# Cross-attention, two layers: dense parts of the first layer in groups of three, small products before the first scores, projections ten slots apart

## The edit

In the first layer the dense parts go in groups of up to three into slot 3 of a step, less one for each small operation already there. The first key projection of layer 1 moves ahead of the first scores, with its split and its write. After the first dense parts TensorE runs 18 products of 512 columns on constant tiles into a PSUM bank that is used later. Two projections that are split into parts (`k0`, `q0`, `k1`, `q1`) have at least 10 slots between the end of one and the start of the next. The bank for an operation is chosen by which is free first. The transpose `y1` comes at least 3 slots later than before, for the last batch one slot earlier. `f1` and `f3` follow `f0` and `f2` directly. Splits on GpSimd may start in the slot behind their projection.

```diff
--- before.py
+++ after.py
@@ -84,6 +84,9 @@
 BATCH_SLOTS = BATCH_STEPS * BANKS
 L1_SLOT = L1_FIRST * UNIT_SLOTS
 PV_AT = 1
+BURST_AT, BURST = 3, 3
+WARM = 18
+SPACING = 10
 EV_AT = 2
 EVACUATE = [(STEPS * n + STEPS - 1 + LAG + 1) * BANKS + EV_AT for n in range(len(UNITS))]
 LAST_PV = EVACUATE[-1]
@@ -109,7 +112,7 @@
     for b in range(B):
         large += [(n, b) for n in ("a0", "w0", "y1", "q1", "a1", "w1", "y2", "f0", "f1", "f2", "f3", "p0", "p1")]
     large.append(("c0", 0))
-    first = [(n, 0) for n in ("k0", "q0", "v0", "v1", "v2", "v3")] + [("flag", 0)]
+    first = [(n, 0) for n in ("k0", "q0", "v0", "v1", "v2", "v3", "k1_0", "flag")]
     for op in first:
         order.append(op)
         pieces.setdefault(-1, []).extend((*op, a) for a in range(parts_of(op[0])))
@@ -122,7 +125,7 @@
         after = {"k0": lambda: [(("k1_1", b - 2), 14)] if b > 1 else [],
                  "q0": lambda: [(("q0", b - 1), 12)], "v": lambda: [(("k0", b), 0)], "k1": lambda: [(("k0", b), 0)],
                  "a0": lambda: [(("o", last[0]), 2)] + ([(("q1", b - 1), 0)] if b else []), "w0": lambda: [(("a0", b), 1)],
-                 "y1": lambda: [(("w0", b), LN_AT[2] + 2)], "q1": lambda: [(("y1", b), 1)],
+                 "y1": lambda: [(("w0", b), LN_AT[2] + (5 if b < B - 1 else 1))], "q1": lambda: [(("y1", b), 1)],
                  "a1": lambda: [(("o", last[1]), 2), (("f3", b - 1) if b else ("q1", B - 1), 0)], "w1": lambda: [(("a1", b), 1)],
                  "y2": lambda: [(("w1", b), LN_AT[0] + 3)], "f": lambda: [(("y2", b), 1)] + ([(("p1", b - 1), 0)] if b else []) + [((f"f{i}", b), 0) for i in range(int(n[1]))],
                  "p": lambda: [(("f3", b), 1)] + [((f"p{i}", b), 0) for i in range(int(n[1]))], "c0": lambda: []}
@@ -145,9 +148,14 @@
     for i, op in enumerate(first):
         bank_of[op] = i % 2
 
+    def next_bank(busy):
+        if busy is not None:
+            return 1 - bank_of[busy]
+        return last_bank if bank_free[last_bank] < bank_free[1 - last_bank] else 1 - last_bank
+
     def start(op, busy):
         nonlocal last_bank
-        bank = 1 - last_bank if busy is None else 1 - bank_of[busy]
+        bank = next_bank(busy)
         bank_of[op], last_bank = bank, bank
         order.append(op)
 
@@ -162,22 +170,25 @@
             used[other] = k + 1
             bank_free[bank_of[other]] = k + 3
 
-    k = 0
+    k, cut, held = 0, -SPACING, None
     while small or large or now:
         row = pieces.setdefault(k, [])
-        while small and small[0][0] <= k and (over or bank_free[1 - bank_of[now[0]] if now else 1 - last_bank] <= k + 2):
+        while small and small[0][0] <= k and not held and (over or bank_free[next_bank(now and now[0])] <= k + 2):
             _, n, b = small.pop(0)
             start((n, b), now and now[0])
             row.append((n, b, 0))
             finish((n, b), k)
         over = k > LAST_PV
-        credit = 1 if over else 0 if k % BANKS == PV_AT and k >= LB else 1 if k < L1_SLOT + LB else 3
+        if k < L1_SLOT + LB:
+            credit = BURST - 1 * len(row) if k % BANKS == BURST_AT else 0
+        else:
+            credit = 1 if over else 0 if k % BANKS == PV_AT else 3
         while credit > 0:
             if now is None:
-                quiet = over or not small or small[0][0] > k + 4
                 can = [(due(*op), i, op) for i, op in enumerate(large) if ready(*op) is not None and ready(*op) <= k
-                       and (quiet or op[0] not in ("f0", "f2"))]
-                if not can or bank_free[1 - last_bank] > k and not over:
+                       and held in (None, op)
+                       and (op[0][:2] not in ("k0", "q0", "k1", "q1") or k >= cut + SPACING)]
+                if not can or bank_free[next_bank(None)] > k and not over:
                     break
                 op = min(can)[2]
                 large.remove(op)
@@ -189,6 +200,9 @@
             credit -= 0 if over else 1
             if now[1] == parts_of(op[0]):
                 finish(op, k)
+                held = (f"f{int(op[0][1]) + 1}", op[1]) if op[0] in ("f0", "f2") and not over else None
+                if op[0][:2] in ("k0", "q0", "k1", "q1"):
+                    cut = k
                 now = None
                 if over:
                     break
@@ -213,7 +227,7 @@
 def split_at(i):
 
     at = SPLITS[i][0]
-    return at if at < 0 else UNIT_SLOTS * -(-at // UNIT_SLOTS)
+    return at if at < 0 else at + 1 if at % UNIT_SLOTS <= 6 else UNIT_SLOTS * -(-at // UNIT_SLOTS)
 
 
 def write_at(i):
@@ -619,11 +633,14 @@
             load(3, row, rows.to_broadcast([P, len(ROW), D]))
             load_x(0)
             load(4, wq1, Wq1.rearrange("(c p) n -> p c n", p=P))
+            for i, (at, _, _) in enumerate(SPLITS):
+                if at == -1 and i >= FIRST:
+                    write(i)
             for k in range(END + 1):
                 for n, b in ops_at(k, ("m",)):
                     max_rows(b)
-                for i in range(FIRST, len(SPLITS)):
-                    if write_at(i) == k:
+                for i, (at, _, _) in enumerate(SPLITS):
+                    if at >= 0 and write_at(i) == k:
                         write(i)
                 for b in range(1, B):
                     if read0_at(b) == k:
@@ -716,6 +733,9 @@
                 t = slice(b * QT, (b + 1) * QT)
                 pool.tensor_scalar(mk[:, t], mk[:, t], -FAR, FAR, ALU.max, ALU.min).then_inc(s_mkc, 1)
 
+            for i, (at, _, _) in enumerate(SPLITS):
+                if at == -1 and i >= FIRST:
+                    split(pool, chain, i)
             biases()
             pool.tensor_copy(identb[:], ident[:]).then_inc(s_eye, 1)
             masks()
@@ -745,8 +765,8 @@
                                        ALU.add).then_inc(s_x1r, 1)
                 for n, b in ops_at(k - LN_AT[1], ("w0",)):
                     inv_std(b, 1)
-                for i in range(FIRST, len(SPLITS)):
-                    if split_at(i) == k:
+                for i, (at, _, _) in enumerate(SPLITS):
+                    if at >= 0 and split_at(i) == k:
                         split(pool, chain, i)
                 b, at = k // (BATCH_STEPS * BANKS), k % (BATCH_STEPS * BANKS)
                 if b < B and at == (BATCH_STEPS - 2) * BANKS:
@@ -1188,6 +1208,9 @@
 
             for n, b, a in PIECES[-1]:
                 dense(n, b, a)
+            pe.wait_ge(s_dinit, 1)
+            for i in range(WARM):
+                pe.matmul(stb[0][:], ones[:, 0:P], ones[:], start=True, stop=True)
             emptied(pe, 0, "flag")
             masked = pe.value_load(flag[0:1, 0:1].bitcast(I32))
             with pe.If(masked != 0):
```

## What the kernel has to compute

```python
# layer 0
q, k, v = x @ Wq + bq, ctx @ Wk + bk, ctx @ Wv + bv      # 32 query heads, 8 key heads, width 8
attn = softmax(q k^T / sqrt(8) + mask)
x = layer_norm(attn v @ Wo + bo + x) * gamma + beta
# layer 1
q = layer_norm(x) * ln1_w + ln1_b @ q_w + q_b            # 16 heads, width 16
k, v = ctx @ k_w + k_b, ctx @ v_w + v_b
hidden = softmax(where(keymask, q k^T / sqrt(16), lowest)) v @ cproj_w + cproj_b + x
y = layer_norm(hidden) * ln2_w + ln2_b
out = hidden + gelu(y @ fc_w + fc_b) @ proj_w + proj_b
```

## The kernel as it stood

| | |
|---|---|
| median of 3 runs | 543.48 us (541.24 to 544.77) |
| profiled execution | 546.0 us, span 544.2 us |
| TensorE (PE) busy | 474.0 us, 87% of the span |
| VectorE (DVE) busy | 309.3 us, 57% |
| ScalarE (ACT) busy | 310.9 us, 57% |
| GpSimd (POOL) busy | 130.0 us, 24% |
| mean granted TensorE clock | 0.903 of full |
| chain that ended last | PE 70%, ACT 11%, DVE 6%, issue 4%, DMA 3% |

### Its profile

One profiled execution on the slowest core, in us unless ns is written; L12 is line 12 of the kernel. 1 busy time (PEld: TensorE's weight loads), 2 busy tenths in 40 slices (PEclk: granted clock), 3 DMA queues, 4 the chain that ended last, 5 costly groups with the idle time before them and its releaser, 6 DMA issues.

```text
span 544.2 us, 7392 instructions
## 1 busy us (share of the span) xinstructions
PE 474.0 (87%) x2657; PEld 204.2 (38%) x2657; DVE 309.3 (57%) x558; ACT 310.9 (57%) x586; POOL 130.0 (24%) x216
## 2 busy tenths in 40 slices
PE   5299999999988989979997999889797996898857
PEld 3123322233322323222222223445453753565745
DVE  4464468766794656867769277696753582020120
ACT  3101157777764857667756366667577467667111
POOL 5204071045250425612325020042200020010010
PEclk9755579999997989989988599999998998899979
DMA  7770463017320056700440003724302000000000
GB/s 234 214 198 20 106 142 108 8 34 153 105 80 1 2 158 189 180 26 2 119 147 21 1 2 92 214 93 125 118 2 90 12 12 0 3 11 10 20 0 20
DMA packets 35291, 41.80 MB, mean 77 GB/s; under 512 B 4016, under 2 KB 30356, under 8 KB 34164
## 3 DMA queue, kind: packets, MB, share of 16 engines
q1 hardware_dynamic: 33996, 40.54, 27.0%
q10 hardware_dynamic: 1256, 0.74, 0.4%
HBM read 25.38 MB, written 15.60 MB: 75 GB/s over the span
## 4 chain that ended last, share of the span: by engine, by line
PE 70%; ACT 11%; DVE 6%; issue 4%; DMA 3%; SPq 3%; POOL 2%; POOLq 0%; ACTq 0%; DVEq 0%
PE sc L1008 16%; PE outp L1060 9%; PE misc L1091 7%; PE misc L1171 5%; PE misc L1165 5%; PE outp L1063 5%; PE st L1034 4%; PE st L1028 4%; PE misc L1084 4%; ACT pt L901 4%; PE misc L1113 4%; PE misc L1078 3%; PE misc L1138 2%; DVE mx L785 2%; SPq L521 2%
## 5 line engine op out<-in xcount | busy, mean ns | idle before, releaser
L785 DVE TENSOR_REDUCE mx<-sc 128x1 f32<-128x512 f32 x384 | 253.1, 687 | 146.8 <-PE sc L1008 145.5
L901 ACT ACTIVATE pt<-st 128x512 f32<-128x512 f32 x256 | 149.3, 601 | 90.8 <-PE st L1028 89.5
L1008 PE MATMUL sc<-stack 48*128 48x512 bf16 (+1 forms) x320 | 123.7, 418 | 11.9 <-DMA stack<-qd 6.4
L901 ACT ACTIVATE pt<-st,kmcol 128x512 f32<-128x512 f32 x128 | 85.0, 689 | 51.2 <-PE st L1034 50.7
L1028 PE MATMUL st<-stack 51*128 51x512 bf16 x256 | 98.8, 405 | 5.8 <-ACT pt L901 5.4
L1008 PEld LDWEIGHTS sc<-stack 48*128 48x128 bf16 (+1 forms) x320 | 26.9, 95 | 128.7 <-DVE mx L785 88.0
L1060 PE MATMUL outp<-pt,vs 128*9 128x512 f32 x512 | 71.0, 627 | 0.0
L698 POOL CAST mparts<-mx 128x16 bf16<-128x16 f32 x24 | 4.8, 199 | 262.6 <-DVE mx L785 262.6
L1091 PE MATMUL misc<-cxT,wk 128*128 128x256 f32 x96 | 42.0, 535 | 5.9 <-DMA wk<-in_Wk 5.5
L1063 PE MATMUL outp<-pt,vs 128*17 128x256 f32 x512 | 36.2, 397 | 0.0
L1165 PE MATMUL misc<-fT,wmlp 128*128 128x256 f32 x128 | 33.0, 396 | 3.6 <-ACT fT L950 2.5
(11 more groups left out here) (85 smaller groups left out, 485.6 us busy)
## 6 DMA issues: line engine op xcount, KB each, us to landing
qd<-parts SPq DMA_DIRECT2D x48, 128.0 KB
kd<-parts SPq DMA_DIRECT2D x48, 128.0 KB
ks<-kd SPq DMA_DIRECT2D x4, 800.0 KB
stack<-kd SPq DMA_DIRECT2D x4, 800.0 KB
stack<-qd SPq DMA_DIRECT2D x6, 384.0 KB, 7.5
cxT<-in_ctxT SPq DMA_DIRECT2D x4, 512.0 KB, 4.5
wmlp<-in_mask SPq DMA_DIRECT2D x1, 2048.0 KB, 8.5
qs<-qd SPq DMA_DIRECT2D x4, 400.0 KB
```

Of the source, the lines that this page charges most:

```text
L785: dve.tensor_reduce(mx[:, n % 2, c:c + 1], sc[k % SR][:], AX.X, ALU.max, negate=True).then_inc(s_sr, 1)
L901: act.activation(pt[:, s % 3, j, :], stb[k % TR][:], ACT.Exp, bias=bias).then_inc(s_ex, 1)
L1008: ins = pe.matmul(sc[k % SR][:], left, right, start=True, stop=not more)
```

## Measured

New time over old: 0.9554, so faster.

The changed kernel took 521.71 us (median of 4, 517.18 to 525.53) against 544.12 us (median of 4) of the kernel before beside it: ratio 0.9554, 95% interval 0.9438 to 0.967. The profiled execution took 525.53 us, the longest of its four runs, with a span of 523.7 us; that of the kernel before took 546.0 us.

A forecast was written before the change was run, and what follows sets the result against it. The prediction took TensorE, at an uneven clock, to bound the first layer. From 543.5 us it took 10 for the first eight steps and 6 for the waits around the transpose: 527.5, say 527 us, range 512 to 541.

The forecast's parts named there:

- 10 us less in the first eight steps: First layer's start: eight steps that took 45 us get faster; 20 us less at full clock, 10 taken.
- fewer dense parts at half clock: First eight steps: their 24 or so dense parts are cut to about 16; half-clock parts cost 1.15 us each.
- 17 with the clock up and 5 without: First eight steps: 17 us less after deferred parts at full clock; only about 5 if the clock falls again.
- priced the 18 products at half clock: Before the first scores: 18 products at 0.43 us take 7.7 us and delay the scores by about 1 us.
- Groups between scores should be neutral.: First layer: during 1.9 us of dense parts VectorE still reduces three full banks, so grouping should be neutral.
- The waits around 169 and 296 us: Second layer's first normalisation makes TensorE wait and the clock fall; worth some 8 and 4 us, 6 counted.
- The way to the other side: First layer: warm-up fails, three parts in a row starve ScalarE's banks, new half-clock stretches: 552 us; slower 0.08.

## Review

### Why the prediction of 527 us held, and where its reasons failed

In this part a unit is the stretch of 16 row maxima of VectorE (one of the 24 units of heads), from the start of its first maximum to that of the next unit; the tail is what follows the last maximum's start. The clock is TensorE's granted clock.

**Main cause.** The time falls by 22 us because the dense parts of the first layer go in groups of three into slot 3 of a step, instead of one per slot. With the groups alone put into the kernel before, it took 517.27 us against 544.73 us beside it, ratio 0.9578; the complete change took 521.71 us, ratio 0.9554; and the complete change with one part per slot again took 541.14 us, ratio 0.9988 with an interval that includes 1. What only the groups bring is the early return of the clock behind the start. In the trace with the groups alone TensorE left half clock at 37 us, fell back from 44 to 47 us, and then kept full clock for over 100 us; in the kernel before it left half clock at 74 us. Units 0 and 1 took 26.2 us instead of 42.5. Units 8 and 16 were 6.7 and 7.3 us shorter there as well, but these two also become short without groups (14.1 and 17.0 us in the complete change with one part per slot, against 21.8 and 23.8 before). That kernel was still no faster than the one before, as its units 0 and 1 took 38.5 us and its unit 11 and tail were 9.8 us longer.

**How much of it lies in the start.** I predicted 10 us less in the first eight steps, and they gave 10.4: units 0 and 1 took 28.7 us instead of 42.5, from a start 3.5 us later. The size was right by luck, the reason was not. I had given it to the 18 warm-up products and to fewer dense parts at half clock, and the 10 was a middle between 17 with the clock up and 5 without. I had priced the 18 products at half clock, 7.7 us ending near 28.3 us; they ran at full clock, 0.22 us each, and ended at 24.3 us. The scores begin at 30.5 us, and the clock falls in between; without the warm-up the kernel took 520.65 us, the same. Fewer parts (15 instead of 22 in the first 32 slots) aren't it either: groups alone have 19 there, and its two units took 26.2 us. What the runs showed in its place is that the clock comes back, to stay for 80 us at least, 17 to 27 us behind the first maximum in all six traced kernels with groups in the first 32 slots, and 46 to 49 us behind it in all three with single parts. With single parts in the changed kernel unit 1 ran wholly at a granted clock of 0.50 and took 25.0 us, against 0.70 and 16.0 us with groups. With groups in the first 32 slots and single parts behind them the kernel took 528.56 us, 12.6 less than with single parts everywhere.

**"Groups between scores should be neutral."** This is the step that failed. I had counted only whether VectorE and ScalarE would starve, at equal TensorE cost per part. Groups are worth 19.4 us (541.14 less 521.71): 12.6 in the first eight steps, the rest behind them, where the clock and small waits aren't told apart. Why grouped parts bring the clock back earlier isn't settled. At half clock a part costs 0.95 us in a group and 1.15 between scores, which alone is 0.2 us a part.

**The waits around 169 and 296 us.** I predicted 6 us from the later place of the transpose, which was to let the normalisation and ScalarE finish before TensorE comes to it. Units 8 and 16 gave 8.5 and 7.8 us, 16 together, so the term was mis-sized, and the wait that it named was not the one in front of either fall of the clock. At 169 us it was a wait of 2.2 us of a turn of outputs for the PSUM bank of the query projection before it, which ScalarE had still to empty; the wait for the normalisation, 1.2 us, lay 10 us earlier. At 296 us it was a wait of 1.4 us for a maximum, while VectorE was busy for 3.96 of 4 us, the statistics of the normalisation among its work. The later transpose alone in the kernel before made it slower, 568.71 us, with unit 16 still at 24.1 us: the wait for the maximum was still there, a turn of outputs now waited 2.1 us for the bank in this unit, the clock fell, and it stayed at 0.50 for 41 us. In the changed kernel with one part per slot the transpose and the projection stood in the same slots as in that slower kernel, the turn went to the other bank by the new bank choice, no wait for a maximum around there was longer than 0.6 us, and unit 16 took 17.0 us. So the later transpose isn't enough; the bank choice alone wasn't tried, nor was what removed the wait for the maximum. With groups the slot grid places the transpose: in the changed kernel's schedule the transposes of batches 0 to 2 stand in slots 131, 195 and 259 with the old distance as with the new.

**What I left out.** Unit 11 takes 22.2 us instead of 16.4, with TensorE waiting 6.0 us, until 217.8 us, for the last stack of batch 3. In the changed kernel the last query projection of the first layer starts in slot 167 instead of 140. The spacing is only part of that: with the spacing of ten slots taken out the projection started in slot 147, but the unit still took 20.1 us, as the wait for the stack fell to 2.9 us and a wait of 2.8 us for a maximum, behind a load of `x` of 8.1 us, came in. With the groups alone the unit took 16.7 us, so the rest of the loss belongs to the other parts of the change, and no run tells which. The tail is 2.9 us longer; it is 92.7 to 94.2 us in the six traced kernels that have the other parts of the change and 89.8 to 90.3 us in the three that are built on the kernel before, the groups alone among them, so it isn't the groups, and no run tells which part it is. These losses, 8.7 us together, nearly cancel the 10 us by which units 8 and 16 gave more than I had summed; the good total owes something to two errors of opposite sign.

**The way to the other side.** ScalarE's banks did starve a little: TensorE's waits for its exponentials in the first layer rose from 5.4 to 12.2 us in total. But none was longer than 1.4 us, and the kernel became faster all the same. The changed kernel still has half-clock stretches in the first layer (6.8 us from 162.6 us, 3.4 us from 193.3 us, and 10.2 us around the wait for the last stack); whether these waits cause the first two wasn't tried.

### What to carry to other kernels

When a trace shows TensorE busy without a break at half clock, look at how its work is dealt, not only at its idle time: the same parts in runs of three instead of one between other products were worth 19 us here (541.14 to 521.71) and 27 us without the rest of the change (544.73 to 517.27), more than all of its other parts together. Avoid placing a small operation on the PSUM bank of a projection that ScalarE still has to empty: such a wait of about 2 us was followed by 41 us at half clock in one place and by 7 us in another, though by none in a third. Try each part of a bundled change alone, since one part gave all of it here and another, alone, cost 4%.

### What the runs showed of the hardware that I had not expected

The granted clock stayed at 0.50 from 19 to 74 us before, with TensorE busy for all of 40 to 72 us, and again for 41 us behind a 2.1 us wait in the run with the later transpose alone. The products were slow in fact: a score product took 0.54 us in that stretch and 0.32 us at full clock. The Trainium skill, page "TensorE: Matmul & The Clock Gate", section "What's actually happening", says that a throttled clock is the default and that activity releases it. By the profile's busy time these stretches don't bear that out, as the engine shows 4.00 us busy in each 4 us window; at 313 us of the kernel before, after 17 us, it did come back. What the chip counts as activity isn't visible in these rows.

The same page's section "HAM oscillation — how this bites in real kernels" warns of idle gaps while waiting for data. The trace agrees for the 6 us gap before the first scores of the changed kernel, at the end of which the clock fell from 1.00 to 0.50, with the warm-up in front of it. In the kernel before it had already fallen at 19.3 us, ahead of its gap. With 40 products that filled the gap the clock was at 0.80 in unit 0, fell twice while TensorE worked beside a busy VectorE, and the kernel was still no faster, at 524.22 us.

The first score came at 27.1 to 27.6 us in three profiled runs and at 29.8 to 30.5 us in the other six. In the run with 40 products these themselves lasted until 28.9 us. In the other five of the six the last write of the first queries took 1.3 to 1.9 us longer and one issue of a transfer on the queue took 2.0 instead of 0.42 us; the groups alone are among them, whose code up to there is that of the kernel before. All four runs with 18 products are among these five, so whether the warm-up has a part in it isn't settled. Some 3 us of a single trace's start can come without any change to it, and unit times compare kernels better than absolute times do.
